# One run-order stage for the edge attention of a graph network: tails' norm, spread, queries/keys/values, scores, merging by source and scatter-adds

**Profiler page.** One profiled execution on the slowest core, in us unless ns is written; L12 is line 12 of the kernel. 1 busy time (PEld: TensorE's weight loads), 2 busy tenths in 40 slices (PEclk: granted clock), 3 DMA queues, 4 the chain that ended last, 5 costly groups with the idle time before them and its releaser, 6 DMA issues. The chain is left out here.

```text
span 5503.8 us, 65192 instructions
## 1 busy us (share of the span) xinstructions
PE 2971.4 (54%) x16909; PEld 2704.1 (49%) x16909; DVE 3437.4 (62%) x11320; ACT 2180.7 (40%) x5397; POOL 3237.1 (59%) x2821
## 2 busy tenths in 40 slices
PE   2775665688688756723323347645777000444364
PEld 1665665688678656623313334444777000444364
DVE  4885343477787678869978855344322684555686
ACT  2663222122588657722236645311000464444300
POOL 2555777556454067468847627675676324777377
PEclk9985777799789656555555556666988555666665
DMA  7996666688688445434437557575544686455453
GB/s 270 306 306 219 210 207 207 204 288 295 197 247 235 144 121 169 154 83 116 117 88 164 158 152 204 159 202 144 82 71 61 222 313 213 118 121 126 102 155 105
DMA packets 860588, 970.98 MB, mean 176 GB/s; under 512 B 557946, under 2 KB 638674, under 8 KB 860222
## 3 DMA queue, kind: packets, MB, share of 16 engines
q1 hardware_dynamic: 475710, 463.71, 27.3%
q0 software_dynamic: 128864, 201.42, 17.7%
q10 hardware_dynamic: 255648, 301.71, 15.9%
HBM read 537.28 MB, written 433.89 MB: 176 GB/s over the span
## 5 line engine op out<-in xcount | busy, mean ns | idle before, releaser
L1413 POOL DMA_INDIRECT gat_G<-gt,IDR x588 | 804.6, 1368 | 432.0 <-POOLq L74 205.8
L1048 POOL DMA_INDIRECT a_gcn_G<-h,IDX x392 | 405.0, 1033 | 350.2 <-PE ps L1118 191.8
L1926 POOL DMA_INDIRECT gate_R<-hy,IDX x392 | 404.4, 1032 | 132.7 <-issue 121.4
L1944 PE MATMUL ps<-ident,gate_R 128*96 128x128 f32 x392 | 90.0, 422 | 678.6 <-DMA gate_R<-hy,IDX 678.6
L1944 PEld LDWEIGHTS ps<-ident,gate_R 128*96 128x96 f32 x392 | 74.9, 199 | 690.2 <-issue 389.8
L1854 POOL DMA_INDIRECT res<-acc_O,IDX x196 | 311.6, 1590 | 170.2 <-ACT acc_O L1847 116.5
L1837 PE MATMUL ps<-acc_MS,acc_S 128*128 128x100 f32 x2744 | 348.9, 295 | 108.8 <-ACT acc_O L1847 84.8
L1837 PEld LDWEIGHTS ps<-acc_MS,acc_S 128*128 128x128 f32 x2744 | 345.4, 211 | 112.4 <-issue 88.1
L1116 PE MATMUL ps<-a_gcn_S,a_gcn_G 128*96 128x128 f32 x1176 | 277.8, 325 | 212.3 <-issue 188.5
L1101 ACT ACTIVATE a_gcn_DG<-ident,META 128x128 f32<-128x128 f32 x588 | 180.9, 388 | 529.2 <-DVE a_gcn_S L1079 529.2
L516 POOL DMA_INDIRECT find_S<-search,find_kc x196 | 199.5, 1018 | 255.6 <-DVE find_kc L510 203.9
(11 more groups left out here) (399 smaller groups left out, 9757.3 us busy)
## 6 DMA issues: line engine op xcount, KB each, us to landing
hx<-r_h_XH ACTq DMA_DIRECT2D x56, 672.0 KB, 4.4
h<-r_h_O ACTq DMA_DIRECT2D x112, 336.0 KB, 4.2
a_gcn_DR<-in_dst_lin SPq DMA_DIRECT2D x84, 448.0 KB, 7.0
hy<-r_out_HY ACTq DMA_DIRECT2D x56, 672.0 KB, 3.0
nr<-gat_N SPq DMA_DIRECT2D x84, 364.0 KB, 2.3
gt<-r_gt_O ACTq DMA_DIRECT2D x56, 364.0 KB
gt<-gat_O SPq DMA_DIRECT2D x56, 364.0 KB, 2.8
res<-prep_zero SPq DMA_DIRECT2D x57, 350.0 KB, 4.3
```

Source lines behind the costliest of these rows:

```text
L1048: po.indirect_dma_start(out=G[:, k, c, :], out_offset=None, in_=table, in_offset=bass.IndirectOffsetOnAxis(ap=rows_of[:, n * C + c:n * C + ...
L1413: po.indirect_dma_start(out=G[:, b, c, :], out_offset=None, in_=table, in_offset=bass.IndirectOffsetOnAxis(ap=index[:, n * C + c:n * C + c ...
L1926: po.indirect_dma_start(out=R[:, k, s * C + c, :], out_offset=None, in_=d["hy"], in_offset=bass.IndirectOffsetOnAxis(ap=g["IDX"][:, column ...
```

**Starting point.**

| stretch of the trace, us | work | length, us |
| --- | --- | --- |
| 0 to 97 | preparation, zeroing of `res` among it | 97 |
| 450 to 1025 (about) | convolution 1 with node stage h2 | 575 |
| 1960 to 2365 | gat layer 0, `qy` first half | 405 |
| 2365 to 2815 | gat layer 1, `first_of_source` | 450 |
| 2815 to 3225 | gat layer 2, `qy` second half | 410 |
| 3225 to 3540 | `qkv_edges`, patch | 315 |
| 3540 to 3835 | `attention` | 295 |
| 3835 to 4305 | `accumulate` | 470 |
| 4305 to 4625 | `out` | 320 |
| 4625 to 5504 | gates, last aggregation | 879 |

**Computes.**

```python
h = relu(layernorm(x))
q = (h[src] @ qW).reshape(e, 4, 24)
k = (h[dst] @ kW).reshape(e, 4, 24)
v = (h[dst] @ vW).reshape(e, 4, 24)
exp_s = exp(clip(einsum('ehd,ehd->eh', q, k), -10, 10))
norms = segment_sum(exp_s, src)[src]
res = segment_sum((exp_s / (norms + 1e-8))[:, :, None] * v, src)
x = x + h + res
```

**Modification.** Four things. (1) `qkv_edges`, the patch, `attention` and `accumulate` become one `attention` in run order: a partition holds 196 edges in a row, a chunk 7 of them, and chunks go from the last to the first, so that a tail's normed row is spread to the edges of its run by a scan along the partition on VectorE. Merging takes 16 + 9 matrix products (4 and 3 tiles) instead of 49, and on GpSimd 4 gathers, 4 scatter-adds, 3 gathers and 3 scatter-adds alternate. (2) The tails' `x + h + res` gets a stage `out_edges` of its own, half as many chunks as `out`. (3) `qy` loses the query product and becomes `plain_y`, 28 double chunks spread 9, 9 and 10 over the three `gat` layers; the third layer also adds x1 itself. (4) `first_of_source` moves beside convolution 1 and compares within 4 and 3 tiles; the zeroing of `res`, now with the tails' rows, moves from the preparation to the second `gat` layer.

```diff
         run(g, find_sources(g), rows(g, "h1"))
-        run(g, aggregate(g, "gcn1"), rows(g, "h2"))
+        run(g, aggregate(g, "gcn1"), rows(g, "h2"), first_of_source(g))
...
-        run(g, gat(g, 0), rows(g, "qy", 0, NCH // 2))
-        run(g, gat(g, 1), first_of_source(g))
-        run(g, gat(g, 2), rows(g, "qy", NCH // 2, NCH))
-        run(g, rows(g, "qkv_edges"))
-        patch_last_rows(nc, t, d, g)
+        run(g, gat(g, 0), plain_y(g, 0, 9))
+        run(g, gat(g, 1), plain_y(g, 9, 18), zero_sums(g))
+        run(g, gat(g, 2), plain_y(g, 18, NCH // 2))
         run(g, attention(g))
-        run(g, accumulate(g))
+        run(g, rows(g, "out_edges"))
         run(g, rows(g, "out"))
...
+    def apply(act, m):
+        n, k, b = chunk_of(m), m % 2, m % 3
+        act.wait_ge(st["nb"], m + 1)
+        act.wait_ge(st["tr"], max(4 * m - 6, 0))
+        act.wait_ge(st["y"], max(m - 1, 0))
         for c in range(C):
...
+            last = act.activation(HS[:, k, c, :], XX[:, b, c, :], ACT.Relu, bias=small[:, k, 4, c:c + 1],
+                                  scale=small[:, k, 2, c:c + 1])
+        last.then_inc(st["hs"], 1)
+        act.wait_ge(st["sp"], max(m - 1, 0))
+        act.activation(FN[:, k, :, 0:C - 1], over(F["same_next"][:, n * C:n * C + C - 1].unsqueeze(1), [P, D, C - 1]), ACT.Copy)
         for c in range(C):
...
+            last = act.activation(HD[:, k, :, c], XX[:, b, C + c, :], ACT.Relu, bias=MK[:, k, 1, c:c + 1],
+                                  scale=MK[:, k, 0, c:c + 1])
+        last.then_inc(st["h"], 1)
...
+    def spread(v, m):
+        n, k, b = chunk_of(m), m % 2, m % 3
+        v.wait_ge(st["hs"], m + 1)
+        v.wait_ge(ysd[k], 32 * (m // 2))
+        v.tensor_tensor(YS[:, k], XX[:, b, 0:C], HS[:, k], ALU.add)
+        v.wait_ge(st["h"], m + 1)
+        v.tensor_tensor(YT[:, k], XX[:, b, C:C2], HD[:, k].rearrange("p e c -> p c e"), ALU.add).then_inc(st["y"], 1)
...
+        v.tensor_tensor_scan(SPR[:, k].rearrange("p e c -> p (e c)")[:, ::-1], FN[:, k].rearrange("p e c -> p (e c)")[:, ::-1],
+                             HD[:, k].rearrange("p e c -> p (e c)")[:, ::-1], 0.0, ALU.mult, ALU.add).then_inc(st["sp"], 1)
...
+    def accumulate(po, m, h):
+        n, k = chunk_of(m), m % 2
+        po.wait_ge(st["de"], 2 * m + h + 1)
+
+        po.wait_ge(add[1 - h], base[f"add{1 - h}"] + (64 * (m + 1) if h else 48 * m))
+        for c in groups[h]:
+            po.indirect_dma_start(out=d["res"], in_=O[:, k, c, :], in_offset=None,
...
+    w.on("sync", (load, 0), (store, 3), before=begin_sp, after=end_sp)
+    w.on("gpsimd", (gather_a, 0), (add_a, 4), (gather_b, 0), (add_b, 4), before=begin_po, after=end_po)
+    w.on("vector", (stats, 1), (build_s, 3), (shift, 1), (scores, 2), (spread, 1), (messages, 2), before=begin_v)
+    w.on("scalar", (merged, 4), (turned, 2), (keep_kv, 2), (root, 1), (apply, 1), (exps, 2), before=begin_act)
+    w.on("tensor", (turn, 2), (multiply, 2), (merge, 3), before=lambda pe: pe.wait_ge(st["w"], 48))
```

More of the change, by code:

```diff
@@ L710, in load @@
         if second is not None:
-            sp.dma_start(R2[:, b], chunk(second, n)).then_inc(ld[b], 16)
+            sp.dma_start(R2[:, b], chunk(second, n, second_row)).then_inc(ld[b], 16)
     def begin_v(v):
@@ L730, in stats @@
             v.wait_ge(st["y"], at("y", n, NB))
[L731 to L737, removed]
+        if sums:
             v.tensor_scalar(rb[:], R2[:, b, :, D:D + HEADS], 1.0e-8, None, ALU.add)
@@ L798, in apply @@
             act.wait_ge(st["y"], at("y", n, HB))
-        if kind == "out":
+        if sums:
             act.wait_ge(sh[b], 16 * j)
@@ L858, in store @@
             act.wait_ge(st["y"], at("y", n))
-        if kind == "out":
+        if sums:
             act.wait_ge(st["yc"], at("yc", n))
-            act.dma_start(chunk(d["hy"], n), HY[:, b]).then_inc(sh[b], 16)
-            act.dma_start(chunk(out, n), Y[:, k]).then_inc(sto[k], 16)
+            act.dma_start(chunk(d["hy"], n, EP), HY[:, b]).then_inc(sh[b], 16)
+            if kind == "out":
+                act.dma_start(chunk(out, n), Y[:, k]).then_inc(sto[k], 16)
             return
[L864 to L868, removed]
+        act.dma_start(chunk(to, n, row), O[:, k]).then_inc(sto[k], 16)
     def end(act):
@@ L936, in sync @@
                     .then_inc(st["w"], 16)
[L937 to L944, removed]
+    n = 32 if layer else 48 if gat is not None else 0
     def vector(v):
@@ L1334, in gat @@
     table = d[("gt", "gt2", "gt3")[layer]]
-    to = d[("gt2", "gt3", "zr")[layer]]
+    to = d[("gt2", "gt3", "x2")[layer]]
     column = R_SRCROW2 if layer else R_SRCROW
@@ new lines, in zero_sums, with clear, store, end @@
+def zero_sums(g):
+    nc, d = g["nc"], g["d"]
+    st = Stage(nc, "zero", ["k", "out"], [])
+    w = Work(st, RES // CR)
+    zero = st.sb("zero", [P, C * (D + HEADS)])
+    def clear(po):
+        po.memset(zero[:], 0.0).then_inc(st["k"], 1)
+    def store(sp, n):
+        sp.wait_ge(st["k"], 1)
+        sp.dma_start(d["res"][n * CR:(n + 1) * CR, :].rearrange("(p c) d -> p (c d)", c=C), zero[:]).then_inc(st["out"], 16)
+    def end(sp):
+        sp.wait_ge(st["out"], 16 * (RES // CR))
+    w.on("gpsimd", before=clear)
+    w.on("sync", (store, 0), after=end)
+    return w
@@ new lines, in plain_y, with rows_of, begin_sp, load @@
+def plain_y(g, start, stop):
+    nc, t, d = g["nc"], g["t"], g["d"]
+    st = Stage(nc, f"py{start}", ["w", "ld0", "ld1", "ld2", "st0", "st1", "var", "root", "nb", "h", "y"], [])
+    w = Work(st, stop - start)
+    C2 = 2 * C
+    A = st.sb("A", [P, 3, C2, D])
+    X = st.sb("X", [P, 2, C2, D])
+    H = st.sb("H", [P, 2, C2, D])
+    Y = st.sb("Y", [P, 2, C2, D])
+    S6 = st.sb("S6", [P, C2, 6])
+    small = st.sb("small", [P, 2, 5, C2])
+    brow = st.sb("brow", [P, D])
+    ld, sto = [st["ld0"], st["ld1"], st["ld2"]], [st["st0"], st["st1"]]
+    def rows_of(table, n, base):
+        return table[base + (start + n) * C2 * P:base + (start + n + 1) * C2 * P, :].rearrange("(p c) d -> p c d", c=C2)
+    def begin_sp(sp):
+        sp.dma_start(brow[:], over(t["gat_b"][2:3, :], [P, D])).then_inc(st["w"], 16)
+    def load(sp, n):
+        sp.wait_ge(st["var"], max(n - 2, 0))
+        sp.dma_start(A[:, n % 3], rows_of(d["x1"], n, EP)).then_inc(ld[n % 3], 16)
+    def begin_v(v):
+        v.wait_ge(st["w"], 16)
+        v.tensor_scalar(brow[:], brow[:], 0.0, None, ALU.max)
+        v.drain()
+    def stats(v, n):
+        k = n % 2
+        v.wait_ge(ld[n % 3], 16 * (n // 3 + 1))
+        v.wait_ge(sto[k], 32 * (n // 2))
+        v.wait_ge(st["h"], max(n - 1, 0))
+        v.tensor_tensor(X[:, k], A[:, n % 3], over(brow[:].unsqueeze(1), [P, C2, D]), ALU.add)
+        v.drain()
+        norm_stats(v, st, X[:, k], small[:, k], S6)
+    def root(act, n):
+        act.wait_ge(st["var"], n + 1)
+        act.activation(small[:, n % 2, 3, :], small[:, n % 2, 1, :], ACT.Sqrt, bias=g["eps_col"][:], scale=1.0 / D)\
+            .then_inc(st["root"], 1)
+    def shift(v, n):
+        v.wait_ge(st["root"], n + 1)
+        norm_shift(v, st, small[:, n % 2])
+    def apply(act, n):
+        k = n % 2
+        act.wait_ge(st["nb"], n + 1)
+        act.wait_ge(st["y"], max(n - 1, 0))
+        for c in range(C2):
+            last = act.activation(H[:, k, c, :], X[:, k, c, :], ACT.Relu, bias=small[:, k, 4, c:c + 1],
+                                  scale=small[:, k, 2, c:c + 1])
+        last.then_inc(st["h"], 1)
+    def sum_y(v, n):
+        k = n % 2
+        v.wait_ge(st["h"], n + 1)
+        v.wait_ge(sto[k], 32 * (n // 2))
+        v.tensor_tensor(Y[:, k], X[:, k], H[:, k], ALU.add).then_inc(st["y"], 1)
+    def store(sp, n):
+        k = n % 2
+        sp.wait_ge(st["y"], n + 1)
+        sp.dma_start(rows_of(d["x2"], n, EP), X[:, k]).then_inc(sto[k], 16)
+        sp.dma_start(rows_of(d["yn"], n, 0), Y[:, k]).then_inc(sto[k], 16)
+    def end_sp(sp):
+        for k in (0, 1):
+            sp.wait_ge(sto[k], 32 * ((stop - start + 1 - k) // 2))
+    w.on("sync", (load, 0), (store, 2), before=begin_sp, after=end_sp)
+    w.on("vector", (stats, 0), (shift, 0), (sum_y, 1), before=begin_v)
+    w.on("scalar", (root, 0), (apply, 0))
+    return w
@@ new lines, in first_of_source, with begin_sp, load, begin_po @@
+def first_of_source(g):
+    nc, t, d = g["nc"], g["t"], g["d"]
+    st = Stage(nc, "fos", ["ld0", "ld1", "k", "dump", "cnt"], [])
+    w = Work(st)
+    SR = st.sb("SR", [P, 2, CR], I32)
+    LOW = st.sb("LOW", [P, 4, 4 * P])
+    junk = st.sb("junk", [P, C, 4 * P])
+    cnt = st.sb("cnt", [P, C])
+    to = st.sb("to", [P, C])
+    dump = st.sb("dump", [P, C])
+    ROW = st.sb("ROW", [P, J])
+    SI = st.sb("SI", [P, J], I32)
+    SF = g["SRF"]
+    ld = [st["ld0"], st["ld1"]]
+    groups = ((0, 1, 2, 3), (4, 5, 6))
+    def begin_sp(sp):
+        sp.dma_start(dump[:], t["dump_row"]).then_inc(st["dump"], 16)
+        sp.dma_start(SI[:], t["src_runs"]).then_inc(st["dump"], 16)
+    def load(sp, n):
```

(185 more changed lines are left out.)

420 lines of the change are left out of this document (126 added, 294 removed).

**Outcome.** The kernel now needs 3.7% less time.

The changed kernel takes 5313.57 us (median; 5299.11 to 5316.26) against 5514.11 us in the same comparison: ratio 0.9627, 95% interval 0.9605 to 0.9648, some 200 us less. The profiled execution's span is 5310.2 us. The forecast was 5245 us, between 5120 and 5370.

A forecast was written before the change was run, and what follows sets the result against it. The prediction took GpSimd's issue and a loop through the engines to bound the new attention, and VectorE the gat layers. Its terms, -110 - 170 - 20 + 35 = -265 us, gave about 5245 us, between 5120 and 5370 us.

The forecast's parts named there:

- The new attention, forecast 810 us: New attention stage: 28 turns of 26 us and 80 us of filling and draining, about 810 us.
- the loop through VectorE, ScalarE and TensorE: New attention: norm, spread and products form a loop from one chunk's spread to the next, 23 to 26 us.
- The three gat layers, forecast -170 us: Gat layers, bound by VectorE: -95 us in the layer with `first_of_source`, about -45 and -30 us in the others.
- The smaller terms: Preparation no longer delayed by zeroing, -20 us; `first_of_source` beside convolution 1, +35 us; `out_edges`, 160 us.
- the 110 us forecast: Attention with `out_edges`: 970 us stand where 1080 us stood, -110 us.
- The forecast's slower case: New attention's loop serializes: turn 37 us, stage 1115 us, half the gat gain lost, 5550 us; slower by over 0.2%: 0.04.
- the two small terms: Preparation without the delay by zeroing, -20 us, and `first_of_source` stretching GpSimd's issues beside convolution 1, +35 us.

**Why the time fell, by less than forecast.**

**The main cause.** Four stages about the attention over edges (1063 us between their barriers) became two (881 us): -182 us of the -194 us between the two profiled spans. The new attention stage takes 708 us because GpSimd issues its gathers and scatter-adds almost without a gap, 1.09 and 1.64 us each and 0.30 us between, 23.2 us per chunk. Two runs show that this issue is what sets the stage: with 3 of 7 scatter-adds per chunk left out the stage lost 71 us (636.7 us), and with 49 in place of 25 merging products per chunk on TensorE it neither lost nor gained (705.1 us; the kernel took 5314.7 against 5313.6 us). Of the 182 us, the alternation of gathers with scatter-adds carries about 49 by the stage: with all gathers first, the stage took 756.5 us, because each second group of scatter-adds waited 2.8 us for the first to land (the kernel took 5340.2 us, only 27 us more). The other 133 us were not isolated by a run; the traces suggest where they come from. GpSimd was busy for 714 of the 1063 us before and for 582 of the 881 us after: the 196 indirect scatters of x + h (201 us of issue before) are gone and plain stores took their place. Against that, the separate stage for the tails' output costs 173 us; and three pipelines that each fill and drain became two.

**The new attention, forecast 810 us.** The forecast put GpSimd's turn at 22 us (measured 23.2) and the loop through VectorE, ScalarE and TensorE at 23 to 26 us, and took 26. The loop is real, but it measured 21.4 us once GpSimd had less to do (3 of 7 scatter-adds left out): it lies just under GpSimd's turn and costs nothing. The term was sized 28 turns of 2.8 us too long, 78 us; filling and draining measured 58 us, not 80. Each turn has two table loads on ScalarE, 1.28 us each: one before the root, inside the loop, and one before the exponential, which runs beside VectorE's addition. The Trainium skill, page "ScalarE: Activation LUTs", section "What ACT_TABLE_LOAD costs", gives 1283 ns for a load, and this trace agrees, 1283 ns. The drain of about 1380 ns that the section adds to it does not show here: a load that started at 2172.76 us was followed by the next activation at 2174.05 us.

**The three gat layers, forecast -170 us, measured -9.** This is the step that failed. The forecast read that VectorE bounds the layers (372 of 450 us busy in the second), took its work away, and expected the time to follow. VectorE's work did go, to 270 us; the time did not, because the new node stage brought a wait of its own. Its two stores are issued one slot late, behind the layer's own stores in SyncE's fixed order; they take about 10 us to land, and VectorE, which needs their buffer for its first addition, stands still until then: 61, 85 and 23 us in the three layers, by the chain of waits. With the stores one slot earlier and nothing else changed the three layers lost 76 us and the kernel took 5221.9 us. The zeroing of the sums, moved into the second layer, was the rival explanation: moved elsewhere alone it changed nothing measurable (5298.3 us, ratio 0.9611 against 0.9627, intervals overlapping). It mattered only behind the first wait: with early stores the second layer stayed at 411 us with the zeroing in it and fell to 382 us without. The stage that took the zeroing became longer by some 13 us on average, and the kernel, 5216.3 us, was no different from that with early stores alone by the intervals.

**What is left of the 170 us.** With both waits gone (stores one slot earlier, zeroing elsewhere) the layers stood at 385, 382 and 398 us, together 113 us below before. The forecast let GpSimd's issue and the ends of a layer hold two of them near 350 us; that bound was too low. In the first layer of that run the 196 gathers followed each other for 327 us with no wait but the gap of 0.30 us (59.4 us in all; the 164.5 us lie before the first gather), and the layer's start and end took 57 us more:

```profile
L1308 POOL DMA_INDIRECT gat_G<-gt,IDR x196 | 267.3, 1364 | 223.9 <-POOLq L75 164.5 <-issue 59.4
```

So GpSimd's issue is what holds the layer there. Before the change, in the layer with `first_of_source`, GpSimd's gathers likewise took 360 us, 1.54 us each, with no other wait than the gap. VectorE, busy as it was, did not bound that layer alone, so taking work from it could shorten the layer only as far as the gathers became shorter:

```profile
POOL gat_G L1413 <- issue: 59.6, 196, 0.3
```

The two engines are tied together: the timeline of the changed kernel shows that a gather takes 1.00 us while VectorE stands still and up to 2.05 us beside some of its work.

```profile
2150.44 2.05 POOL L1308 DMA_INDIRECT gat_G<-gt,IDR  x1 [0.30 <-issue]
2152.79 1.00 POOL L1308 DMA_INDIRECT gat_G<-gt,IDR  x1 [0.30 <-issue]
...
2160.64 1.01 POOL L1308 DMA_INDIRECT gat_G<-gt,IDR  x1 [0.30 <-issue]
2161.95 1.83 POOL L1308 DMA_INDIRECT gat_G<-gt,IDR  x1 [0.30 <-issue]
2164.08 1.01 POOL L1308 DMA_INDIRECT gat_G<-gt,IDR  x1 [0.30 <-issue]
```

VectorE's standstill runs from 2151.7 to 2161.3 us, and the gathers that start inside it, up to the one at 2160.64, are short; so is the one at 2164.08, beside VectorE's statistics, while the one at 2161.95 runs beside a two-input addition. Over the three layers of that trace, 127 of the 588 gathers ran with VectorE wholly idle and took 1.00 us on average; the 76 that ran beside a scan for at least 0.5 us, and beside next to no other two-input work, took 1.91 us. The Trainium skill, page "SBUF — State Buffer", section "SBUF: two separate sides", says that VectorE and GpSimd share a pair of ports, which some VectorE operations hold for a whole instruction; these rows fit that, and no run here takes the port by itself.

**The smaller terms.** The preparation lost 32 us, forecast 20: it had waited for the zeroing stores to land. Convolution 1 with `first_of_source` grew by 15 us, forecast 35: GpSimd's gathers there were stretched only from 1.016 to 1.071 us in one group and not at all in the other. The separate stage for the tails' output took 173 us, forecast 160.

**The sum.** That the total lay in the range was luck: two errors had opposite signs, 161 us too much hoped of the gat layers and 72 us too little of the attention with the tails' output. Had the attention given only the 110 us forecast, the kernel would have stood near 5386 us, above the range's 5370. The smaller terms came out 32 us better than forecast, the untouched stages 14 us longer. The forecast's slower case, an attention turn of 37 us, did not come near; its price was also added up wrongly, since its own terms (a stage of 1115 us, 160 us for the tails' output, half the gat gain, the two small terms) give about 5640 us, not 5550.

**What to carry to other kernels.**

A busy engine is not yet the bound: look whether another one, here GpSimd with its gathers, goes through the stage without a wait. Taking work off the busiest engine gives time back only if what replaces it brings no wait: ask of every buffer when its store is issued, not only when its data is ready, since a store behind another work's stores in a fixed order can cost its whole landing. A loop through several engines and one engine's issue are not added but compared, so a step that is shortened under the longer of them (here 24 merging products per chunk) buys nothing. A transfer moved out of one stage must be counted in the stage that takes it.

**What the runs showed of the hardware.**

In the new attention a scatter-add of 128 rows holds GpSimd for 1.54 us at the least, a gather for 0.99 us, with 0.30 us between two that wait for nothing; they land a median 3.3 and 3.2 us after issue. A gather beside a scan on VectorE takes up to twice as long as one beside an idle VectorE (1.91 against 1.00 us on average in the gat layers). With 49 instead of 25 merging products per chunk TensorE's mean granted clock over the same 520 us was 0.87 instead of 0.77, and half as many instructions again took 29% more busy time; how much of that is the clock and how much the other mix of products is not separated.
